# A post-LN attention and mixture-of-experts block on eight cores: the 16 products of a constant tile at TensorE's start left out

## The chip, the cores and the metric

The kernel runs on the eight cores of one Trainium2 chip, in one launch. Each core has five engines that run their own instruction streams and meet at semaphores: TensorE (PE, with its weight loads as PEld), VectorE (DVE), ScalarE (ACT), GpSimd (POOL) and SyncE (SP), which issues most DMAs. The metric is the device time in microseconds of the slowest core. The profile's times count from the first instruction of a core.

## The reference

One transformer block after the post-LN pattern, over 4 sequences of 1024 tokens with 256 features: block-sparse attention of 16 heads, then a mixture of 64 routed experts (8 per token) and 2 shared ones.

```python
qkv = x @ w_qkv.T + b_qkv
scores = einsum('bhqd,bhkd->bhqk', q * scale, k) + mask   # own block of 128, block 0 of every 24
out = einsum('bhqk,bhkd->bhqd', softmax(scores), v)
x = layernorm(x + out @ w_out.T + b_out)
probs = softmax(x @ router_w + router_b); tw, ti = top_k(probs, 8)
routed = sum_e gate_e * (silu(x @ w1[e] + b1[e]) @ w2[e] + b2[e])
shared = sum_s silu(x @ sw1[s] + sb1[s]) @ sw2[s] + sb2[s]
x = layernorm(x + routed + shared)
```

## The kernel before

Core 2b + h takes half h of sequence b: 512 query tokens and all 1024 key tokens. No core speaks with another. Every product that must be exact to float32 is made of float16 pieces: an operand is split into a high part (ScalarE) and the rest, a low part (VectorE), and TensorE adds high x high, low x high and high x low.

The order on each engine is written out by hand, and semaphores join the engines. The opening, which the change touches, goes like this.

SyncE issues the input loads (line 351): weights of the first 128 features (`wa`), tokens of these features (`xk`), then both for the second 128, then the weights of values and output (the last load of `wa`), with small inputs and the first expert weights between and behind. ScalarE splits off the high parts in the same order (line 458, `xh` and `wah`; semaphore `s_high` counts them), VectorE the low parts (line 608, `xl` and `wal`; `s_low`).

TensorE's program starts with a wait for a constant tile `ones`, which VectorE fills, and 16 products of that tile with itself into PSUM bank 7 (lines 900 to 902), 128x512 each. Then come six projections (`PROJECTIONS`: keys of two halves and queries, for each of two groups of heads), each over two halves of the features, term by term as its pieces become ready (lines 903 to 928, products at line 879), each closed by a bias product (line 895, `s_prj`). ScalarE and VectorE read the six banks (lines 464 and 614) and leave key and query pieces in `kh`, `kl`, `qh` and `ql`; DMAs of SyncE, GpSimd and ScalarE lay these into stacks `ks` and `qs` (line 339). While they run, TensorE computes six of the 16 half blocks of the values (line 870, `values_after(0)` at line 1064). Then the attention proper begins with products for row maxima (lines 973 and 976), which wait for the first stacks; VectorE reduces them (line 641), and scores (line 1020), exponentials, sums over values (line 1031), output projection, first layer norm, router, and 40 chunks of experts (line 870 again) follow.

Bank 7 is written anew before anything reads it.

Of the kernel before, what the change touches and what calls it, by code (L numbers as in the profile page):

```python
# [11 lines left out]
def post_ln_block_kernel(  # L12
# [30 lines left out]
    AX = mybir.AxisListType  # L43

    _, KD, L = x_keys.shape
    _, NT, D = out.shape
    Q = NT * TB
    NB = L // TB
    _, _, E = router_w.shape
    _, NC = hidden_bias.shape  # L50
    NG, _, GW = w_ffn.shape
# [7 lines left out]
    _, BW = bias_rows.shape  # L59
# [91 lines left out]
    with ctx:  # L151
        def sb(name, shape, dt=f32):
            return ctx.enter_context(nc.sbuf_tensor(name, shape, dt))

        def sem(name):
            return ctx.enter_context(nc.semaphore(name))
# [8 lines left out]
        ones = sb("ones", [128, Q], f16)  # L165
# [60 lines left out]
        ps = ctx.enter_context(nc.psum_tensor("ps", [128, 8, 512], f32))  # L226
# [26 lines left out]
        s_init = sem("vector_setup_steps")  # L253
# [35 lines left out]
        s_n2 = [sem(f"ln2_done{h}") for h in range(2)]  # L289
        s_out = sem("output_stored")  # L290
        SETUP_DVE = 5
        WARM_UPS = 16

        evicted = [n + 1 for n in range(len(PROJECTIONS))]

# [563 lines left out]
        def _(pe):  # L859
# [37 lines left out]

            ALL = slice(0, Q)

            pe.wait_ge(s_init, 1)  # L900
            for _ in range(WARM_UPS):
                pe.matmul(ps[:, 7, :], ones[:, 0:128], ones[:, :], start=True, stop=True)
            pe.wait_ge(s_high, 2)
            projection(0, 0, ((0, 0),), True)
            pe.wait_ge(s_high, 3)
# [408 lines left out]
```

## Time and profile before

| | us |
|---|---|
| three runs | 215.83, 217.25, 197.77 |
| their median | 215.83 |
| the profiled execution | 198.03 |
| its span (slowest core, core 2) | 196.3 |
| the spans of all cores | 193.5 to 196.3 |
| TensorE busy, core 2 | 172.8 (88%) |
| VectorE, ScalarE, GpSimd busy | 125.1, 106.7, 75.1 |

### The profile page before, as it was taken

To read this page: it belongs to the slowest core of one execution; us is meant where nothing else is said; L and a number is where in the kernel's file an instruction comes from. 1 tells how busy PE (TensorE), PEld (TensorE's weight loads), DVE (VectorE), ACT (ScalarE), POOL (GpSimd) and SP (SyncE) were. 2 spreads that over 40 slices of the span, in tenths; PEclk is the share of its full clock that TensorE was granted. 3 is DMA by queue.
4 is the path that set the end of the run, shared out by engine and by line. 5 is a ranking of instruction groups with operands and counts; after the bars stand their busy time and mean duration, and the time that the engine had idled before them with its cause. 6 is when DMAs were issued, how large, how long until landed. Compare 5 with 4: busy or idle time off the path is not lost.

```text
span 196.3 us, 4198 instructions; the slowest of 8 cores (193.5 to 196.3 us)
## 1 busy us (share of the span) xinstructions
PE 172.8 (88%) x1700; PEld 112.5 (57%) x1700; DVE 125.1 (64%) x243; ACT 106.7 (54%) x167; POOL 75.1 (38%) x100
## 2 busy tenths in 40 slices
PE   4999586678788669799999999999999999999990
PEld 1447253235444438586666766666666666666780
DVE  6899489975983313747652467697788445555473
ACT  2456011363759593689664566666686444444542
POOL 8685999999999999600000000000000000000000
PEclk9999889955999999999999999999999999999997
DMA  5998880442232414140014999916817200000003
GB/s 144 244 273 303 222 202 1 153 166 121 77 142 49 174 23 194 17 200 0 0 30 115 213 212 213 271 50 222 182 29 160 54 3 0 0 3 0 0 0 107
DMA packets 8058, 22.42 MB, mean 114 GB/s; under 512 B 1220, under 2 KB 2084, under 8 KB 6760
## 3 DMA queue, kind: packets, MB, share of 16 engines
q1 hardware_dynamic: 6696, 14.99, 30.7%
q0 software_dynamic: 1200, 6.98, 10.4%
q8 instruction: 13, 0.21, 0.5%
q10 hardware_dynamic: 144, 0.20, 0.4%
q14 instruction: 5, 0.04, 0.1%
HBM read 19.11 MB, written 0.66 MB: 101 GB/s over the span
## 4 chain that ended last, share of the span: by engine, by line
PE 69%; DVE 11%; DMA 8%; ACT 4%; issue 3%; SPq 2%; POOL 1%; DVEq 0%; ACTq 0%
PE ps L870 56%; DVE mx L641 6%; PE ps L1031 4%; DMA wa<-w_attn 4%; DMA qs<-mrl 3%; PE ps L973 3%; DMA qs<-xk 2%; DVE gx L641 1%; PE ps L976 1%; PE ps L1020 1%; PE ps L1172 1%; ACT kh L464 1%; ACT L522 1%; POOL qs L339 1%; DVE braw L595 1%
## 5 line engine op out<-in xcount | busy, mean ns | idle before, releaser
L870 PE MATMUL ps<-gh,probs 128*128 128x256 f16 x320 | 54.4, 273 | 0.0
L870 PE MATMUL ps<-xh,gh 128*128 128x512 f16 (+1 forms) x172 | 47.8, 364 | 0.7 <-ACT xh L507 0.7
L538 ACT ACTIVATE wa<-ps,bcol 128x512 f32<-128x512 f32 x40 | 27.3, 686 | 34.5 <-PE ps L870 34.5
L870 PE MATMUL ps<-gl,probs 128*128 128x256 f16 x160 | 43.6, 273 | 0.0
L870 PEld LDWEIGHTS ps<-gh,probs 128*128 128x128 f16 x320 | 31.3, 98 | 11.3
L495 ACT ACTIVATE probs<-ps 128x1024 f32<-128x1024 f32 (+1 forms) x24 | 22.3, 955 | 13.5 <-PE ps L1020 13.3
L440 POOL TENSOR_TENSOR gl<-graw,gh 128x512 f16<-128x512 f32 x24 | 27.0, 1149 | 0.0
L641 DVE TENSOR_REDUCE mx<-ps 128x2 f32<-128x512 f32 x32 | 20.5, 683 | 6.7 <-PE ps L973 6.3
L870 PE MATMUL ps<-xh,gl 128*128 128x512 f16 (+1 forms) x86 | 24.3, 364 | 0.0
L870 PEld LDWEIGHTS ps<-xh,gh 128*128 128x128 f16 x172 | 16.6, 98 | 11.2 <-ACT xh L507 1.2
L756 DVE TENSOR_TENSOR probs<-xk,probs 128x512 f16<-128x512 f32 x32 | 21.9, 685 | 0.1
L549 ACT ACTIVATE probs<-xk 128x512 f16<-128x512 f32 x32 | 19.9, 623 | 2.8 <-DVE xk L751 2.8
L870 PEld LDWEIGHTS ps<-gl,probs 128*128 128x128 f16 x160 | 15.7, 98 | 1.8
L1031 PE MATMUL ps<-probs,vs 128*17 128x64 f32 (+2 forms) x352 | 13.6, 298 | 1.5 <-ACT braw L503 1.1
L432 POOL TENSOR_SCALAR graw<-graw 128x512 f32<-128x512 f32 x24 | 14.2, 620 | 0.3
L435 POOL TENSOR_SCALAR gh<-graw 128x512 f16<-128x512 f32 x24 | 14.2, 612 | 0.0
L870 PEld LDWEIGHTS ps<-xh,gl 128*128 128x128 f16 x86 | 8.4, 98 | 8.9
L973 PE MATMUL ps<-ks,qs 64*128 64x256 f16 x64 | 7.3, 311 | 6.6 <-DVE mx L641 3.9
L751 DVE TENSOR_TENSOR xk<-wa,ps 128x512 f32<-128x512 f32 x8 | 5.5, 688 | 11.9 <-PE ps L1172 11.9
L765 DVE SCALAR_TENSOR_TENSOR gl<-graw,gh 128x512 f16<-128x512 f32 x16 | 11.0, 685 | 0.0
L1020 PE MATMUL ps<-qs,ks 64*128 64x64 f16 (+2 forms) x176 | 9.1, 235 | 1.8 <-DMA qs<-mrl 1.5
L751 DVE TENSOR_TENSOR xk<-wa,last_spread 128x512 f32<-128x512 f32 x8 | 5.5, 692 | 8.1 <-ACT wa L538 8.1
(153 smaller groups left out, 247.1 us busy)
## 6 DMA issues: line engine op xcount, KB each, us to landing
graw<-w_ffn POOLq DMA_DIRECT2D x6, 1024.0 KB, 5.2
graw<-w_ffn SPq DMA_DIRECT2D x4, 1024.0 KB, 8.9
qs<-gate_rows SPq DMA_DIRECT2D x4, 512.0 KB, 7.7
last_spread<-gate_rows SPq DMA_DIRECT2D x4, 512.0 KB, 9.6
ks<-gate_rows SPq DMA_DIRECT2D x4, 512.0 KB, 16.2
xk<-x_keys SPq DMA_DIRECT2D x2, 512.0 KB, 5.5
wa<-w_attn SPq DMA_DIRECT2D x2, 256.0 KB, 4.6
wa<-w_attn SPq DMA_DIRECT2D x1, 512.0 KB, 7.3
```

The lines of the kernel that those rows point to most:

```text
L432: pool.tensor_scalar(src[:, cols], src[:, cols], SW, 1.0, ALU.mult, ALU.mult).then_inc(s_split, 1)
L435: pool.tensor_scalar(high[:, cols], src[:, cols], 1.0, 1.0, ALU.mult, ALU.mult).then_inc(s_split, 1)
L440: pool.tensor_tensor(low[:, cols], src[:, cols], high[:, cols], ALU.subtract).then_inc(s_split, 1)
L495: act.activation(probs[unit % 2][:, 2 * c:2 * c + 2, 0:w], ps[:, score_bank(n, 0):score_bank(n, 0) + 2, 0:w], ACT.Exp, scale=HD**-0.5 / SQ ...
L538: act.activation(hs[c % 4], ps[:, c % U_BANKS, :], ACT.Silu, bias=bcol[:, c:c + 1], scale=1.0 / (SX * SW)).then_inc(s_silu, 1)
L549: act.activation(hh[c % 4], hc[c % 4], ACT.Copy).then_inc(s_hh, 1)
L641: dve.reduce_max(dst, src, axis=AX.X).then_inc(s_free, 1)
L756: dve.tensor_tensor(hl[c % 4], hc[c % 4], hh[c % 4], ALU.subtract).then_inc(s_hl, 1)
L870: last = pe.matmul(dst, s, m, start=start and n == 0, stop=stop and n == len(terms) - 1, skip_group_check=skip)
L973: last = pe.matmul(ps[:, banks[e], 256 * j:256 * j + 256], qs[head, q, c, TB * t:TB * t + TB], keys, start=True, stop=True)
L1020: last = pe.matmul(ps[:, score_bank(n, e), dst:dst + w], ks[head_rows(e), q, c, TB * i:TB * i + TB], qs[head_rows(e), q, c, src:src + w], ...
L1031: last = pe.matmul(ps[32 * g:32 * g + HD + 1, SUMS, dst:dst + w], vs[:, i, 4 * q + g, :], probs[unit % 2][:, g, src:src + w], start=u == 0 ...
```

## The change

The constant of the count, the wait for the constant tile and the loop of 16 products are taken out; the first wait of TensorE is now the one for the first token half. The other engines' programs are as they were.

```diff
         SETUP_DVE = 5
-        WARM_UPS = 16
...
             ALL = slice(0, Q)
 
-            pe.wait_ge(s_init, 1)
-            for _ in range(WARM_UPS):
-                pe.matmul(ps[:, 7, :], ones[:, 0:128], ones[:, :], start=True, stop=True)
             pe.wait_ge(s_high, 2)
             projection(0, 0, ((0, 0),), True)
```

TensorE's first rows in the program before are these (`ones` is the constant tile, `ps` all of PSUM):

```order
L902 MATMUL ps<-ones 128x512 x16
L879 MATMUL ps<-xh,wah 128x512 x2
L879 MATMUL ps<-xh,wal 128x512 x2
L879 MATMUL ps<-xl,wah 128x512 x2
L879 MATMUL ps<-xh,wah 128x64
```

And these are its first rows in the changed program, whose lines stand one lower ahead of the loop:

```order
L878 MATMUL ps<-xh,wah 128x512 x2
L878 MATMUL ps<-xh,wal 128x512 x2
L878 MATMUL ps<-xl,wah 128x512 x2
L878 MATMUL ps<-xh,wah 128x64
```

The first row is gone, and the rows of the projections follow each other as before.

## Rows read from the trace of the kernel before

**Rows 1.** Spans of the cores and their mean granted TensorE clock.

```profile
core 2: 196.3 us, clock 0.958
core 3: 196.2 us, clock 0.961
...
core 5: 194.3 us, clock 0.971
```

**Rows 2.** Chain of work that ended last, core 2: start us, us, what.

```profile
5.62 7.34 DMA wa<-w_attn
...
18.11 3.22 DMA qs<-xk
...
21.68 0.42 PE ps L973 x4
```

**Rows 3.** Chain of work that ended last, core 5.

```profile
7.79 0.64 ACT xh L458
...
8.45 3.18 DVE xl L608 x2
...
11.68 3.66 PE ps L879 x28
...
22.24 0.37 PE ps L973 x4
```

**Rows 4.** Timeline of weight loads, core 2: start us, us, engine, line, what.

```profile
2.87 0.13 PEld L902 LDWEIGHTS ps<-ones 128*128 128x128 f16 x2 [2.87 <-DVE ones L596]
...
5.41 0.15 PEld L902 LDWEIGHTS ps<-ones 128*128 128x128 f16 x1 [0.28 <-issue]
5.75 1.61 PEld L902 LDWEIGHTS ps<-ones 128*128 128x128 f16 x8 [0.19 <-issue]
```

**Rows 5.** Timeline of weight loads, core 5.

```profile
3.28 0.15 PEld L902 LDWEIGHTS ps<-ones 128*128 128x128 f16 x1 [0.27 <-issue]
...
8.40 0.15 PEld L902 LDWEIGHTS ps<-ones 128*128 128x128 f16 x1 [0.27 <-issue]
8.82 0.11 PEld L902 LDWEIGHTS ps<-ones 128*128 128x128 f16 x1 [0.28 <-issue]
```

**Rows 6.** Timeline of TensorE's products, core 2.

```profile
12.56 0.38 PE L895 MATMUL ps<-ones,bpair 128*128 128x512 f16 x1
13.25 0.39 PE L879 MATMUL ps<-xh,wah 128*128 128x512 f16 x1 [0.32 <-DVE xl L608]
...
14.79 0.38 PE L895 MATMUL ps<-ones,bpair 128*128 128x512 f16 x1
```

**Rows 7.** Timeline of TensorE's products, core 5.

```profile
9.27 0.59 PE L879 MATMUL ps<-xh,wah 128*128 128x512 f16 x2
```

**Rows 8.** Timeline of ScalarE, core 2.

```profile
5.91 1.15 ACT L458 ACTIVATE xh<-xk 128x512 f16<-128x512 f32 x2 [0.53 <-DMA xk<-x_keys]
...
15.50 0.59 ACT L464 ACTIVATE xk<-ps 128x512 f16<-128x512 f32 x1
```

**Rows 9.** Timeline of VectorE, core 2.

```profile
6.58 2.43 DVE L608 SCALAR_TENSOR_TENSOR xl<-xk,xh 128x512 f16<-128x512 f32 x2 [0.46 <-ACT xh L458]
```

**Rows 10.** Stretches of core 7: busy us by engine (instructions), granted clock, DMA.

```profile
38.00:40.00 2.00, 1.74 (x9) 0.50 (x9) 1.70 (x4) 0.91 (x1) 1.97 (x3) 0.50 0.00 0
...
46.00:48.00 2.00, 1.87 (x38) 1.60 (x42) 1.83 (x3) 1.24 (x2) 2.00 (x4) 0.50 0.97 324
```

**Rows 11.** Stretches of core 2, the same columns, PE first.

```profile
20.00:22.00 2.00, 0.44 (x7) 0.14 (x4) 0.00 (x0) 0.00 (x0) 1.92 (x5) 1.00 0.79 175
22.00:24.00 2.00, 1.16 (x12) 0.68 (x11) 1.73 (x3) 0.00 (x0) 2.00 (x4) 0.68 0.88 230
24.00:26.00 2.00, 1.99 (x19) 1.42 (x18) 1.87 (x4) 0.17 (x1) 2.00 (x5) 0.50 1.06 306
26.00:28.00 2.00, 1.63 (x23) 0.96 (x21) 1.24 (x2) 0.43 (x1) 2.00 (x3) 0.97 0.83 194
```

**Rows 12.** A stretch of core 3, the same columns.

```profile
26.00:28.00 2.00, 1.99 (x20) 1.43 (x18) 1.88 (x4) 0.00 (x0) 2.00 (x5) 0.50 1.01 260
```

## Prediction

> **What bounds the kernel now.** I read the spans of the cores first, because the time is that of the slowest of eight. The profiled execution took 198.03 us; its slowest core, core 2, spans 196.3 us [rows 1], so 1.73 us lie outside the span. The median of the three runs shown is 215.83 us, 17.8 us more; the lowest of them, 197.77 us, is within 0.3 us of the profiled execution. Two of the three were disturbed runs, so the sum below is made against 198.03 us.
>
> The change touches only the first microseconds of TensorE, so the second view is the chain of work that ended last, up to the first score products for the maxima (line 973), and I read it on two cores. On core 2 the chain does not touch TensorE at all before 21.68 us: it runs through the load of the last attention weights, ScalarE, and the transfer that builds the query stacks, which ends at 21.33 us [rows 2]. On core 5, where the tokens landed later, it does: from 11.68 us TensorE goes through projections and value products without a break worth naming until the maxima begin at 22.24 us [rows 3]. So the opening has two limits, loads on core 2 (and core 3) and TensorE on core 5 (cores 0 and 6 read alike). The load-bound cores are the slow ones: 196.3 and 196.2 us against 194.3 us for core 5 [rows 1]. TensorE can therefore lose 2.0 us on core 5 before that core becomes the slowest.
>
> The third view is the timeline of TensorE's weight loads, one per warm-up product, because it shows the clock. On core 2 each load up to 5.41 us takes 0.15 us behind 0.28 us of idle time, so they come 0.43 us apart, and the eight from 5.75 us on take 1.61 us, some 0.2 us apart [rows 4]: 512 columns in 0.43 us is the 1.2 GHz level, in 0.21 us the 2.4 GHz level. On core 5 the loads are still 0.42 us apart at 8.82 us [rows 5], and the first two real products, at 9.27 us, have the short spacing (0.59 us for two) [rows 7]. Core 2 begins the warm-ups at 2.87 us [rows 4], and so does core 5, whose third load comes at 3.28 us [rows 5]. So after the first product the clock rose in between 5.75 − 2.87 = 2.9 us (core 2) and 9.27 − 2.87 = 6.4 us (core 5), and the other cores lie between.
>
> **The change part by part.** It removes 16 products of 128x512 and one wait. Nothing is added and no other instruction changes its place; no DMA moves. The removed products wrote a PSUM bank that nobody read from them. They cost time only where the first real product was ready earlier: on core 2 the first half of the tokens is split at about 6.5 us (two halves from 5.91 us in 1.15 us) [rows 8], while the first real product began behind the warm-ups. On core 5 the same half was ready at 8.43 us (7.79 + 0.64) [rows 3] and the product began at 9.27 us. So the removal gives TensorE an earlier start, 0.8 us on core 5, and takes away the raised clock. The first of these is worth nothing by itself: the products that follow wait for VectorE's low halves, which end at about 9.0 us on core 2 (6.58 + 2.43) [rows 9] and 11.63 us on core 5 (8.45 + 3.18) [rows 3]. The four products before them fit ahead of that even at 0.43 us each.
>
> What it costs is half of the time for which the clock stays low after that wait, because work at 1.2 GHz takes twice as long.
>
> *Core 2.* Products begin at 6.5 us. With the two bounds the clock rises between 9.4 and 12.9 us. From 9.0 us on that loses (9.4 − 9.0)/2 = 0.2 us to (12.9 − 9.0)/2 = 1.95 us. Two covers lie behind it: TensorE waited 0.32 us for the tokens' low half at 13.25 us, and the third projection ended at 14.79 + 0.38 = 15.17 us [rows 6], 0.33 us before ScalarE took it up at 15.50 us [rows 8]. What is left at the query stacks is 0 to 1.3 us, 0.4 us in the middle (rise at 11.15 us). If the last weights came early and ScalarE waited for TensorE instead, 1.1 us would show in the middle case. Core 2: 196.3 + 0.4 = 196.7 us, at most 197.6.
>
> *Core 5.* Products would begin at 8.43 us, but have two gaps ahead of 11.68 us, where they wait for VectorE; the warm-ups had none. The earliest rise is 8.43 + 2.9 = 11.3 us, a loss of zero. Since the gaps are there I count from 11.68 us, when the stream closes up: rise between 14.6 and 18.1 us, a loss of 1.45 to 3.2 us, 2.3 us in the middle. Nothing covers it: projections, ScalarE's and VectorE's evictions, the stacks and the value products all follow TensorE there, and the maxima stand right behind the values. Core 5: 194.3 + 2.3 = 196.6 us, bounds 194.3 and 197.5.
>
> Core 3 has the late weights too and should stay at 196.2 us. Two cores are at 196.6 to 196.7 us by their middles, both reach 197.5 at their upper ends, and the time is the highest of eight such draws, so I take the point between middle and upper end, 197.1 us. With 1.73 us outside the span: **198.8 us**, 0.8 us (0.4%) more than the profiled execution. The shift is carried to the end one to one, as maxima, scores and all later stages follow each other.
>
> The Trainium skill, "TensorE: Matmul & The Clock Gate", Part 1, says for modelling that the ramp of the clock costs less than 1% of a typical kernel's span; by that, as an estimate, the time would stay under 200.0 us. The trace agrees with the size: 0 to 3.2 us on a core by the rows above.
>
> **The rivals.**
>
> *The clock stays low for much longer (slower).* The place is core 5 from 11.68 us on. For it: on core 7 the clock was granted at 0.50 in every 2 us stretch from 38 to 48 us, with TensorE busy 1.74 us of the first and 1.87 us of the last [rows 10], so a low level can last 10 us through a broken stream. Against it: TensorE's stream from 11.68 to 22.24 us on core 5 is closed [rows 3], and on core 2 a stretch with 1.99 us busy of 2 was followed by a return to 0.97 [rows 11]. Price: half of the low time; low through to the maxima it is the 10.6 us of work once more. It decides from a span of 200.3 us on (198.03 x 1.02 = 202.0, less 1.73): a loss of 6.0 us on core 5, low for 12 us. With a loss of 7 us the time is 194.3 + 7 + 1.7 = 203.0 us. The Trainium skill, "TensorE: Matmul & The Clock Gate", section "Why this matters for your kernels", asks to keep TensorE busy without breaks and warns of gaps between bursts, after which the clock is back at the half rate; by that rule the gaps ahead of 11.68 us speak for this rival.
>
> *Everything is covered (no change).* The load-bound cores set the time and their slack of 0.65 us suffices, and core 5 loses under 2.0 us. Then the time is that of core 2 as it is, 198.0 us. For it: the chain of core 2, which does not pass through TensorE. Against it: all of eight cores have to fall on the mild side.
>
> *The clock is kept where it fell (faster).* On core 2 TensorE stood idle before the maxima, 1.56 of the 2 us from 20 to 22 us, and then the granted clock fell to 0.50 and came back after 26 us [rows 11]. If the value products end later, the idle time shrinks, and the clock may stay up. By the granted shares 0.68, 0.50 and 0.97 it was low for 1.3 + 2.0 + 0.1 = 3.4 us, so this gives back at most 1.7 us on core 2; core 3, at 0.50 too from 26 to 28 us [rows 12], would gain as well. The slowest is then core 5 with a loss of 1.45 to 2.3 us, 195.8 to 196.6 us, and the time 197.5 to 198.3 us. Against it: core 2's idle time would have to shrink by more than its forecast shift of 0.4 us. It cannot reach 2% (194.1 us), for core 5 as it is now already gives 194.3 + 1.73 = 196.0 us.
>
> **How the numbers follow.** Forecast, 198.4 to 200.3 us: 0.60. All covered, 198.0: 0.20. The clock kept, some 197.5: 0.10. Low for long, over 201: 0.08, nearly all of it over 2%. A gain of over 2% by something not seen here: 0.02. The range that leaves out no more than 2 in 10: 197.3 to 201.0 us; its upper end is a loss of 5.0 us on core 5 (194.3 + 5.0 + 1.7), beyond the bounds by 1.8 us for other starts of the loads. A difference of 2%, 4 us, is about what a measurement of this kernel can tell from none: faster 0.02, same 0.90, slower 0.08.
>
> **What would show it.** Right: the first projection products 0.43 us apart from the moment the tokens are split, with no product before; the spacing falls to 0.22 us some 3 to 6 us after the stream closes up; the stream behind VectorE's low half, now 28 products in 3.66 us on core 5 [rows 3], takes 1.5 to 3 us longer on a core like that one, and projection 0's bias product ends up to 2 us later than 12.56 + 0.38 = 12.94 us [rows 6] on a core like core 2; the chain of core 2 still runs through the weights' load. Wrong: the first products already at the short spacing (then nothing is lost and the time is 198.0 us), or a low clock still at 20 us (rival one), or maxima on core 2 that begin later than 23 us.

## The result and the profile after

The changed kernel took 201.46 us (median of 4 runs, 200.41 to 203.84). The ratio to the kernel before is **1.0172, 95% interval 1.011 to 1.0235**: slower, by an amount whose interval holds 2%. (The ratios leave out disturbed runs: those in which the cores of one die (0 to 3, or 4 to 7) fell behind, as in 215.83 and 217.25 us of before, and those over 1.5% above the fastest run of the same kernel.) The same program, measured twice more in later batches of twelve runs, gave 1.0081 and 1.0094, at 200.32 and 199.94 us. So it is slower by about 1%, and 198.8 us was too low.

The cores of the profiled execution (201.54 us), against [rows 1]:

```profile
core 2: 195.6 us, clock 0.970
...
core 5: 197.0 us, clock 0.972
...
core 7: 199.8 us, clock 0.944
```

The chain of work on core 5, which answers to [rows 3] (start us, us, what):

```profile
1.20 7.29 DMA xk<-x_keys
...
9.19 7.72 PE ps L878 x33
...
20.88 0.51 POOL qs L338
21.39 3.50 DMA qs<-xk
24.89 0.35 issue
25.25 0.42 PE ps L969 x4
```

And on core 2, against [rows 2]:

```profile
1.20 7.19 DMA xk<-x_keys
...
9.10 6.82 PE ps L878 x33
...
20.51 3.16 DMA qs<-xk
...
24.02 0.42 PE ps L969 x4
```

Two things are new. The first is the expected one: the first projection products run at the low clock level. TensorE's timeline on core 5, which answers to [rows 7]:

```profile
9.19 1.13 PE L878 MATMUL ps<-xh,wah 128*128 128x512 f16 x2 [9.19 <-ACT xh L457]
10.11 1.06 PE L878 MATMUL ps<-xh,wal 128*128 128x512 f16 x2
...
14.37 0.63 PE L878 MATMUL ps<-xh,wah 128*128 128x512 f16 x1
14.80 0.58 PE L878 MATMUL ps<-xh,wal 128*128 128x512 f16 x1
15.22 0.38 PE L878 MATMUL ps<-xl,wah 128*128 128x512 f16 x1
15.44 0.19 PE L878 MATMUL ps<-xh,wah 128*128 128x64 f16 x1
...
25.25 0.39 PE L969 MATMUL ps<-ks,qs 64*128 64x256 f16 x4 [1.43 <-DMA qs<-xk]
```

Products of 512 columns start 0.43 us apart up to 15.22 us (14.37 to 14.80, 14.80 to 15.22) and 0.22 us apart behind it.

The second is not: the last row. TensorE now stands idle for 1.43 us ahead of the maxima and waits for a transfer into the query stack. In the kernel before, core 5 went from the values into the maxima without such a wait [rows 3]. That transfer is the third one that GpSimd issues (three transfers `qs<-xk` of 32 KB, line 338, 339 before), and it took 3.50 us here. Core 0 shows the two kernels at nearly equal times; GpSimd's timeline, before:

```profile
18.79 1.75 POOL L339 DMA_DIRECT2D qs<-xk  x3 [3.80 <-ACT xk L464]
```

and after:

```profile
18.57 1.75 POOL L338 DMA_DIRECT2D qs<-xk  x3 [3.26 <-ACT xk L463]
```

GpSimd issues the three 0.22 us earlier than before, and yet the maxima begin 1.17 us later. TensorE on core 0, before:

```profile
22.56 0.39 PE L973 MATMUL ps<-ks,qs 64*128 64x256 f16 x4
```

and after:

```profile
23.73 0.40 PE L969 MATMUL ps<-ks,qs 64*128 64x256 f16 x4 [1.50 <-DMA qs<-xk]
```

The DMA view of core 0 by stretches shows what moved. Queue q8 carries instructions (packets, MB, share of 16 engines); an issue's row ends with KB and median us to landing. Before, 18 to 20 us:

```profile
q8 instruction: 1, 0.02, 4.1%
...
qs<-xk POOLq DMA_DIRECT2D x2, 32.0 KB, 2.1
```

After, 20 to 22 us (there is no row of q8 from 18 to 20):

```profile
q8 instruction: 1, 0.02, 4.3%
...
qs<-xk POOLq DMA_DIRECT2D x1, 32.0 KB, 3.6
```

One packet of instructions occupies one DMA engine for 4.1% of 16 x 2 us, 1.3 us. In the kernel before it came ahead of the third query transfer (19.07 against 20.04 us), which took 2.17 us. Now it comes 1.15 us behind its issue (20.96 against 19.81 us), and the transfer takes 3.57 us. Whose instructions they are is seen from the counts on the page, of core 7:

```profile
PE 172.3 (86%) x1684; PEld 111.8 (56%) x1684; DVE 125.5 (63%) x243; ACT 106.9 (54%) x167; POOL 75.9 (38%) x100
...
q8 instruction: 13, 0.21, 0.4%
```

Only TensorE has a program of that length: 3,368 rows over 13 packets are 259 rows to a packet, and 0.21 MB over 13 are 16 KB. The Trainium skill, "Runtime: NRT & Kernel Launch", section "Instruction fetch mechanics", says that an engine's program is brought in by blocks of 16 KiB, 256 instructions, over a DMA queue of its own, and that crossing a block is mostly hidden. The counts agree. TensorE itself shows no wait for the packet in the opening: from 18 us to the maxima its only wait in this profile, on each of the eight cores, is the one for the query transfer.

The sixteen products are 32 instructions of TensorE, a weight load and a product each. Without them every block boundary should lie 32 instructions later in the work. On core 0 the first fetch of the opening came in the kernel before when 149 rows of TensorE had begun, 32 of them the sixteen products (19.07 us); now it comes after 183. In rows of other work that is 66 later, not 32, so the rows that have begun do not mark the boundary itself, and why the shift is larger stays open. That the place goes with the count shows in the runs below: with 32 instructions put back (e1 and the two of e5) the fetch comes after 149 rows again on 15 of 24 cores, against 171 to 213 in the three profiles of the changed kernel.

### The profile page after: what moved, and what is told of

The parts are those of the page before. It is cut to its first block, busy times and chain, and to the rows that moved or that the text cites. A ratio compares the mean times of both kernels' runs of the same rounds, so it can differ in the third digit from the quotient of the medians.

```text
span 199.8 us, 4166 instructions; the slowest of 8 cores (194.4 to 199.8 us)
## 1 busy us (share of the span) xinstructions
PE 172.3 (86%) x1684; PEld 111.8 (56%) x1684; DVE 125.5 (63%) x243; ACT 106.9 (54%) x167; POOL 75.9 (38%) x100
## 3 DMA queue, kind: packets, MB, share of 16 engines
q0 software_dynamic: 1200, 6.98, 11.4%
## 4 chain that ended last, share of the span: by engine, by line
PE 71%; DVE 11%; DMA 8%; issue 4%; ACT 3%; POOL 1%; SPq 0%; DVEq 0%; ACTq 0%; POOLq 0%
PE ps L869 55%; DVE mx L640 6%; PE ps L1027 4%; DMA xk<-x_keys 4%; PE ps L878 3%; PE ps L969 3%; DMA qs<-mrl 2%; DMA qs<-xk 2%; PE ps L972 1%; DVE gx L640 1%; DVE xl L607 1%; PE ps L1016 1%; PE ps L1168 1%; ACT L521 1%; POOL qs L338 1%
## 5 line engine op out<-in xcount | busy, mean ns | idle before, releaser
L878 PE MATMUL ps<-xh,wah 128*128 128x512 f16 (+2 forms) x20 | 5.8, 336 | 9.2 <-ACT xh L457 9.2
L969 PE MATMUL ps<-ks,qs 64*128 64x256 f16 x64 | 8.0, 336 | 5.2 <-DVE mx L640 2.8
L1016 PE MATMUL ps<-qs,ks 64*128 64x64 f16 (+2 forms) x176 | 9.7, 240 | 1.8 <-DMA qs<-mrl 1.2
```

Of the source, the lines that this page charges most:

```text
L878: pe.matmul(ps[:, n, dst], (wah, wal)[a][:, k, col0:col0 + 128], (xh, xl)[b][:, k, tokens], start=start and k == 0 and a == b == 0, stop=F ...
L969: last = pe.matmul(ps[:, banks[e], 256 * j:256 * j + 256], qs[head, q, c, TB * t:TB * t + TB], keys, start=True, stop=True)
```

## The theories and the eleven further runs

**Fetch theory.** The cost is the displaced instruction fetch: it now falls on the query transfer for which the maxima wait. **Clock theory.** The cost is the low clock of the opening, as the prediction had it. The change does both at once, so the runs set the clock (by the work in front) and the place of the fetch (by the number of instructions in front) apart.

Means over the eight cores of each profiled execution. *Lag*: start of the fetch less issue of the third query transfer. *Transfer*: that one's issue to landing. *Idle*: from the last value product's end to the first maxima. *Maxima*: their start less the landing of the first tokens. *Rise*: the clock's, after the first projection product.

| kernel | rise, us | lag, us | transfer, us | idle, us | maxima, us | ratio to before (95%) |
|---|---|---|---|---|---|---|
| before | up before | -0.97 | 2.35 | 0.76 | 15.06 | 1 |
| after | 5.6 | 0.80 | 3.27 | 1.45 | 16.76 | 1.0172 (1.011 to 1.0235) |
| after_again | 4.7 | 0.85 | 3.24 | 1.49 | 16.21 | 1.0081 (1.004 to 1.0122) |
| after_third | 5.0 | 0.78 | 3.26 | 1.57 | 16.51 | 1.0094 (1.0039 to 1.0148) |
| e1_16x64 | 4.7 | -0.71 | 2.38 | 0.53 | 15.42 | 1.0003 (0.9948 to 1.0059) |
| e5_64waits | 4.7 | -0.79 | 2.46 | 0.56 | 15.63 | 1.0006 (0.9955 to 1.0058) |
| e5_64waits_again | 5.2 | -1.05 | 1.97 | 0.15 | 15.44 | 0.9999 (0.9943 to 1.0055) |
| e2_128x64 | up before | 0.00 | 2.94 | 1.87 | 16.47 | 1.0165 (1.0108 to 1.0222) |
| e7_merged | up before | 0.13 | 3.04 | 1.58 | 15.80 | 1.0041 (0.9989 to 1.0093) |
| e3_32x256 | up before | -1.55 | 2.17 | 0.57 | 14.79 | 1.004 (0.9991 to 1.009) |
| e6_8x64 | 4.8 | 0.10 | 2.82 | 1.00 | 15.82 | 1.0041 (0.9998 to 1.0084) |
| e6_32x64 | 4.0 | -1.27 | 2.12 | 0.63 | 15.03 | 1.0041 (1.0003 to 1.0079) |
| e8_merged_only | 4.8 | 2.02 | 2.79 | 1.26 | 16.06 | 0.9992 (0.9911 to 1.0072) |

The table reads the openings alone.

**after_again.** The changed kernel as it is.

> The changed kernel once more, as the measure for the runs beside it. Both theories: some 1.5 to 2% over the kernel before (about 201 us against 198 us), the maxima begin at 24 to 25 us on most cores, the third transfer of query pieces that GpSimd issues takes 3.0 to 3.6 us on most cores, and the first fetch of TensorE's instructions (a packet of the queue of instructions) starts 1 us after that transfer is issued.

It took 200.32 us against 199.5 of before: less than the first 1.0172 and than the 1.5 to 2% that was expected, but its interval excludes 1. Transfer and idle time repeat to 0.04 us.

**e1_16x64.** The same 32 instructions, an eighth of the columns, so the fetch is where it was and the clock is low when the tokens come.

```diff
-        WARM_UPS = 16
+        WARM_UPS, WARM_COLS = 16, 64
...
-                pe.matmul(ps[:, 7, :], ones[:, 0:128], ones[:, :], start=True, stop=True)
+                pe.matmul(ps[:, 7, 0:WARM_COLS], ones[:, 0:128], ones[:, 0:WARM_COLS], start=True, stop=True)
```

> The 16 products are back, but of 64 columns each instead of 512: TensorE's instruction stream has its old length, and the products are over by about 5 us, long before the tokens, so the clock is low when the projections begin. Theory 1 (the clock alone costs the time): as the changed kernel, 1.5 to 2% over the kernel before, maxima at 24 to 25 us. Theory 2 (half of the cost is a fetch of TensorE's instructions, which 32 instructions fewer have moved onto the transfer of the query stacks): the fetch starts about 1 us ahead of the third query transfer again, this transfer takes 1.7 to 2.4 us instead of 3.0 to 3.6, the maxima begin 1 us earlier than in the changed kernel, and the time is 0.5 to 1.2% over the kernel before.

The chain on core 5:

```profile
8.40 7.56 PE ps L879 x33
...
20.53 2.35 PE ps L870 x42
22.88 0.37 PE ps L973 x4
```

The stream of 33 products is as slow as in the changed kernel (7.56 against 7.72 us), the clock as low, and yet the maxima follow the values at once, and the time is that of before, 199.3 us against 199.5. The 0.5 to 1.2% that was still put down to the clock did not show. The low clock alone costs nothing that these runs can tell from zero; the interval of the ratio reaches 0.6%.

**e5_64waits.** The changed kernel with 64 waits for the constant tile in place of the products. In the trace they make 32 more rows of TensorE, done by 6.13 us, while the first tokens land at 6.98 us or later; the lag shows that they move the fetch as 32 instructions do. No work, no clock.

```diff
             ALL = slice(0, Q)
 
+            for _ in range(64):
+                pe.wait_ge(s_init, 1)
             pe.wait_ge(s_high, 2)
```

> The changed kernel with 64 waits on a semaphore that has long been set ahead of TensorE's first product. They become 32 instructions that wait for nothing: the instruction stream has the old length, and TensorE does no product ahead of the tokens at all. Theory 1 (the low clock costs the time): as the changed kernel, 0.8 to 1.7% over the kernel before, third query transfer 3.0 to 3.6 us on most cores. Theory 2 (the place of the instruction fetch costs it): as the kernel before within 0.5%, the fetch some 1 us ahead of the third query transfer, which takes 1.7 to 2.4 us on most cores, although the clock rises 3 to 6 us after the first projection product.

This edit undoes the displacement and brings back neither the products nor the clock, and the loss is gone: 199.19 us against 199.72 of before. It was run again beside the changed kernel:

> The changed kernel with 64 waits that are already met in place of the 16 products, worth 32 instructions in the program, once more beside the changed kernel: no product ahead of the inputs, low clock, the fetch back at its old place. Fetch theory: 0.996 to 1.005 with a transfer of 2.2 to 2.6 us, and 0.6% or more under the changed kernel of the same batch. Clock theory: the ratio of the changed kernel, within 0.3%.

> The changed kernel once more, beside the other two on the same chip, since its two ratios so far were 1.0172 and 1.0081. Fetch theory: 1.008 to 1.017, third query transfer 3.0 to 3.5 us on the mean of eight cores. Noise theory (the earlier ratios were chance): 1.000 to 1.005.

198.68 us against 199.94 us for the changed kernel, ratios 0.9999 and 1.0094. Core 2 of the kernel with the waits, the chain:

```profile
10.89 5.07 PE ps L878 x28
...
20.53 2.35 PE ps L869 x42
22.88 0.37 PE ps L971 x4
```

Its stream of 28 products takes 5.07 us where 3.66 was the length with the clock up [rows 3], and the maxima stand right behind the values. The packet of instructions comes from 18 to 20 us on this core:

```profile
q8 instruction: 1, 0.02, 3.5%
```

and the third query transfer is issued after it, from 20 to 22 us, with the short time to landing:

```profile
qs<-xk POOLq DMA_DIRECT2D x2, 32.0 KB, 1.9
```

This pair is the plainest proof that the place of the fetch, and not the missing products, makes the loss. One reservation: over all runs of that batch the median of before, 200.08 us, is no lower than that of the changed kernel. The lowest runs keep the order: 196.76 us before, 196.90 with the waits, 198.82 changed. The mean of the eight cores' spans, which scatters less than the slowest core, keeps it over all runs too: its median is 195.5 us for the changed kernel, 194.8 with the waits and 194.8 before. In the batch of e1 it is 196.0 us for the changed kernel, 195.0 for e1 and 194.8 before. So with the clock low in both, the moved fetch alone makes 0.7 to 1.0 us of a core's span.

**e2_128x64.** As many columns as before in 128 products, 224 instructions more, 256 more than in the changed kernel: a whole block, so a fetch should lie where it lies in the changed kernel, with the clock up.

```diff
+        WARM_UPS, WARM_COLS = 128, 64
```

> The same 8192 columns ahead of the inputs as in the kernel before, but as 128 products of 64 columns: TensorE works as long as before and the clock should be up when the projections begin, but its instruction stream is 224 instructions longer. If a fetch brings 256 instructions, the next fetch then falls 32 instructions later than in the kernel before, as in the changed kernel. Theory 1 (clock alone): as the kernel before, within 0.5%, maxima at 22 to 23.5 us. Theory 2 (clock and fetch): the fetch lies on the third query transfer, which takes 3.0 to 3.6 us, the maxima begin about 1 us later than in the kernel before, and the time is 0.3 to 0.8% over it.

On core 2 (the chain):

```profile
18.89 3.40 DMA qs<-xk
...
22.65 0.47 PE ps L973 x4
```

1.0165 with the clock up before the first product, so a loss of this size does not need the low clock. It is no clean proof of the fetch theory. The fetch came 0.80 us earlier against the transfer's issue than in the changed kernel (lag 0.00 us), the loss is twice the 0.3 to 0.8% that was expected, and its additional fetch came at 9.8 to 12.9 us, among the input loads, and may have cost something there.

**e7_merged.** The sixteen products stay; the two blocks of 64 columns in each query projection's short products become one, 24 instructions fewer. The clock stays up, the fetch comes later.

```diff
-                    for i, (tokens, dst) in enumerate(((slice(0, HALF), slice(0, HALF)),
-                                                       (slice(TB, TB + HALF), slice(HALF, TB)),
-                                                       (slice(2 * TB, TB + Q), slice(TB, Q)))):
-                        products(n, k, tokens, dst, terms, start and i == 0)
+                    blocks = lambda w: w[:, k, 0:2 * TB].rearrange("p (b n) -> p b n", n=TB)[:, :, 0:HALF]
+                    is_key, c, _ = PROJECTIONS[n]
+                    col0 = D * is_key + 128 * c
+                    for a, b in terms:
+                        pe.matmul(ps[:, n, 0:TB], (wah, wal)[a][:, k, col0:col0 + 128], blocks((xh, xl)[b]),
+                                  start=start and k == 0 and a == b == 0, stop=False, skip_group_check=True)
+                    products(n, k, slice(2 * TB, TB + Q), slice(TB, Q), terms, False)
```

> The kernel before with its 16 products, but the two 64-column pieces of each query projection merged into one product of the same 128 columns: 24 instructions fewer ahead of the fetch, no column fewer, and the clock raised as before. Theory 2: the fetch moves by about 24 instructions, to 0 to 1 us behind the issue of the third query transfer, which takes about 3 us on most cores; time 0.4 to 1.2% over the kernel before. Theory 1: the time of the kernel before, within 0.4%.

Core 5's chain:

```profile
19.72 3.07 DMA qs<-xk
...
23.14 0.42 PE ps L976 x4
```

The transfer did what was expected, 3.04 us in the mean, without any change of clock. The time is inconclusive: 1.0041, and the interval holds both 1 and 1.009.

**e8_merged_only.** That edit on the changed kernel, nothing put back: the fetch 56 instructions later than before, near the end of the transfer.

> The changed kernel (no products of the constant tile, low clock in the opening) with the two key blocks of each projection's short products taken in one product, which leaves 24 instructions of TensorE out: the first instruction fetch falls another 24 instructions later in the program, 56 behind where it stood before, about when the values end. Fetch theory: it now comes behind the third query transfer's landing or close to it, so the transfer falls back from the 3.27 us of the changed kernel to 2.2 to 2.6 us, the wait of TensorE ahead of the maxima shrinks to under 0.7 us, and the ratio to the kernel before is 0.995 to 1.005 although nothing was put back and the clock is as low as in the changed kernel. Clock theory (the low clock sets the time): the ratio stays at 1.008 to 1.017 and the transfer's duration does not matter. Any-shift theory (every other place of the fetch than the tuned one costs): 1.008 or more.

It came apart by cores. TensorE's first maxima on core 0:

```profile
21.36 0.40 PE L972 MATMUL ps<-ks,qs 64*128 64x256 f16 x4
```

and on core 3:

```profile
23.77 0.40 PE L972 MATMUL ps<-ks,qs 64*128 64x256 f16 x4 [3.12 <-DMA qs<-xk]
```

On four cores (0, 1, 6, 7) the fetch came 1.5 to 1.8 us behind the issue and the transfer had its 1.7 to 2.1 us; on cores 2 and 4, where the lag was 1.0 and 1.2 us, it took 3.5 and 4.1 us. Core 3 had 4.3 us at a lag of 1.7, and core 5 2.9 us with the fetch far behind the landing; so at a late lag the outcome varies, and something else slows this transfer at times. The mean, 2.79 us, misses the 2.2 to 2.6 that was expected. The time, 0.9992, is against the clock theory and against the idea that any other place costs (both 1.008 or more), although its interval is wide.

**e3_32x256 and e6.** Place as a dose: twice the instructions at half the columns (clock up), and 8 and 32 products of 64 columns (clock low).

```diff
+        WARM_UPS, WARM_COLS = 32, 256
```

> The same 8192 columns as 32 products of 256 columns: the clock as in the kernel before, and the first fetch of instructions 32 instructions earlier. Theory 1 (clock alone): no difference to the kernel before. Theory 2: the fetch ends well ahead of the third query transfer, which takes 1.7 to 2.4 us; no difference or up to 0.5% faster than the kernel before, since in two cores of that kernel the fetch still met the transfer.

> 8 products of 64 columns ahead of the inputs: 16 instructions instead of 32, clock low. Theory 2: the fetch falls half way, 0.3 to 0.6 us later than in the kernel before, close to the issue of the third query transfer, so this transfer still takes about 3 us on most cores and the time is 0.5 to 1.5% over the kernel before. Theory 1: as the changed kernel.

> 32 products of 64 columns ahead of the inputs: 64 instructions, clock low. Theory 2: the fetch falls some 0.8 us earlier than in the kernel before and clear of the transfer on all cores but those where the tokens land early; transfer 1.7 to 2.4 us, time as the kernel before or up to 0.5% below. Theory 1: as the changed kernel, 0.8 to 1.7% over the kernel before.

With 32 instructions more than before (e3, e6_32x64) the lag is -1.55 and -1.27 us and the transfer 2.17 and 2.12 us, shorter than before's, as expected; with 16 fewer (e6_8x64) it is 2.82 us, between before and after, as expected. The times don't follow in such steps: 1.004 for all three, where 1.005 to 1.015 was expected of e6_8x64. The mean of the cores' spans, over all runs, lies 0.2 us (e3), 0.5 us (e6_32x64) and 0.7 us (e6_8x64) above before. A gain of e3 or e6_32x64 over before was held possible and did not come; what e6_32x64 loses elsewhere stays open. No version here beats the kernel before.

**All cores together.** The thirteen profiled executions, 104 cores, sorted by lag:

```
lag of the fetch, us   cores   transfer mean, us   lowest to highest
under -2                  4         1.82             1.71 to 1.89
-2 to -1                 29         1.97             1.71 to 2.69
-1 to -0.3               11         2.24             1.90 to 2.99
-0.3 to 0.3              23         2.97             2.49 to 3.70
0.3 to 0.8                9         3.32             2.81 to 3.93
0.8 to 1.2               20         3.40             2.98 to 4.34
1.2 to 1.6                3         3.47             1.73 to 4.59
over 1.6                  5         2.59             1.72 to 4.33
```

For lags of 0.8 to 1.2 us the transfer lands 1.03 to 1.26 us after the fetch's packet ends on 17 of 20 cores. That looks like a part of the transfer standing behind the packet on one DMA engine; the order of packets inside that engine was not looked at, so this last step is argued, while the dependence on the place is shown.

## Why the prediction was wrong

**"Nothing is added and no other instruction changes its place; no DMA moves."** This step failed. A DMA moved: TensorE's instruction fetch, which goes with the count of instructions and not with what they do. It added about 1.0 us to the query transfer (3.26 us in the mean of the three profiles of the changed kernel, 2.27 in those of e1 and the two of e5), and the transfer is what the maxima of the changed kernel wait for on every core. The term was missing from the sum, from the rivals and from the range.

**The base.** This did not fail. The sum stood on the profiled execution, 198.03 us, and over the runs that the ratios use the kernel before had medians of 198.12, 198.63 and 197.82 us in the later batches. The changed kernel had 201.46, 199.69 and 199.62 us by the same measure, 0.8 to 2.7 us over the forecast. Over all runs its later medians, 200.32 and 199.94 us, fall inside the stated range of 197.3 to 201.0 us. That is luck, as is the right direction: both were worked out as losses by the clock.

**The clock.** The mechanism was right: spacing 0.43 us from the first product on, and a rise afterwards. The rise came 4.0 us (core 2) to 7.7 us (cores 3 and 4) behind the first product, 5.6 in the mean, against bounds of 2.9 to 6.4. The term was too big. Core 5 was to lose 2.3 us at the middle, and 1.45 at least once the stream had closed up; against the landing of its tokens its values end 0.9 us later than before (23.82 - 8.48 = 15.34 us, before 22.24 - 7.77 = 14.47). VectorE's two low halves, whose end was taken over as 3.18 us after their start [rows 3], were done in 1.92 us in this execution:

```profile
9.17 1.92 DVE L607 SCALAR_TENSOR_TENSOR xl<-xk,xh 128x512 f16<-128x512 f32 x2 [3.26 <-ACT xh L457]
```

so the stream closed up earlier and was low while it would have waited. In the three kernels with low clock and early fetch the maxima come 0.4 us later than before in the mean (15.5 against 15.06 us), and the time does not move (1.0003, 1.0006, 0.9999, each within 0.6%). The rule of the Trainium skill cited above, "TensorE: Matmul & The Clock Gate", Part 1, that the ramp costs less than 1%, agrees with these three; the estimate worked out from it, under 200.0 us, was passed by two of the three medians of the changed kernel (201.46 and 200.32 us, against 199.94), for the reason of the first step.

**One to one, and the chain of core 2.** The maxima come 1.4 us later in the mean of the three profiles of the changed kernel (16.5 against 15.06 us); 1.4 of 199.5 is 0.7%, the size of the two later ratios, and below the first one's interval, so what the first measurement lost beyond it stays open. What follows the maxima is as long as before: 172.2, 172.5 and 171.8 us against 172.0 in the mean. The chain of core 2 was to stay with the weights' load; there the tokens landed 2.5 us later in this execution (8.39 us, before 5.89), so it ran through TensorE. Of the signs that were named for a wrong prediction one occurred: maxima on core 2 later than 23 us (24.02). It came from the late tokens: against their landing the maxima of core 2 stand at 15.6 us, before at 15.8.

**The rivals.** A clock that stays low for much longer did not happen in the opening; the latest rise, on core 4, was at 16.74 us. The clock kept where it fell did not show either, as the unchanged length behind the maxima says; low stretches go on coming in some cores and not in others, as on core 7 of the changed kernel (us, busy by engine, granted clock, DMA):

```profile
45.00:49.00 4.00, 3.73 (x36) 1.37 (x36) 1.98 (x5) 1.90 (x2) 4.00 (x8) 0.50 0.75 256
```

and go with which core ends last: core 7, low from 37.5 to 54.6 us, took 175.1 us behind the maxima; core 5, low from 42.5 to 52.7 us, took 171.8. "Everything is covered" comes nearest to what the runs with the fetch put back show, 1.000, though their maxima come 0.4 us later; the changed kernel would have ended near there if its fetch had not moved.

## What to carry to other kernels

Removing or adding instructions moves that engine's instruction fetches, here the first one by 1.8 us against the transfer (lag -0.97 to 0.80 us), and a fetch is a DMA: in the profile, look for the instruction queue in narrow stretches around the transfer that the critical engine waits for, before and after. To learn what some work costs, take it out and leave as many instructions in its place; otherwise two effects are measured as one. And do not take the size of a small effect from a handful of runs: four of the changed kernel gave 1.0172, twelve gave 1.0081 and 1.0094, and the mean of the cores' spans told an effect of 0.4 to 0.5% that the medians over all runs hid.

## What the hardware showed that was not expected

One packet of 16 KB with instructions, 0.9 to 1.7 us on one DMA engine, goes with a landing 1.0 to 1.4 us later of a transfer of 32 KB when it starts between 0.3 us ahead of that transfer's issue and 1.2 us behind it (1.97 us at a lead of 1 to 2 us, 2.97 us within 0.3 us, 3.40 us at 0.8 to 1.2 us behind). Sixty-four waits kept TensorE's program busy from 2.85 to 6.13 us and cost no time that the opening shows, since the tokens come later anyhow; they move the fetch like 32 instructions of work. Low clock for 2.9 to 9.0 us of the opening (e1 and the two of e5, by core) cost less than these ratios can tell from zero in a kernel of 200 us.
